# Turning the routing weights by transposes, and another order in the first and the last batch of a fused adaLN, scan and mixture-of-experts kernel

## The edit

Three things change. TensorE turns the routing weights over with four transposes in place of four matmuls against the identity. VectorE makes the zero experts' product of the first batch at pair 14 in place of pair 11. In the last batch, `weigh` and the high part of pairs 13 and 14 come one pair after their SiLU, and those of pair 15 right behind it.

```diff
 # ScalarE, experts()
-                    if p >= LEAD or has_prev:
+                    if not has_next and p == PAIRS - 1:
+                        high_part(q - 1, (p - 1) % 4)
+                    elif p >= LEAD or has_prev:
                         high_part(q - LEAD, (p - LEAD) % 4)
+                    if not has_next and p == PAIRS - 2:
+                        high_part(q - 1, (p - 1) % 4)
...
             experts(B - 1, 1, True, False, False)
-            for q in range(B * PAIRS - LEAD, B * PAIRS):
-                high_part(q, q % 4)
+            high_part(B * PAIRS - 1, (PAIRS - 1) % 4)
 # VectorE, experts()
-                    if p >= LEAD:
+                    if not has_next and p == PAIRS - 1:
+                        weigh(q - 1, p - 1, c)
+                    elif p >= LEAD:
                         weigh(q - LEAD, p - LEAD, c)
...
-                    if p == (4 if has_prev else 11):
+                    if p == (4 if has_prev else 14):
                         zero_experts(c, par)
...
                     if has_prev or p != LEAD:
                         take_up(q, p)
+                    if not has_next and p == PAIRS - 2:
+                        weigh(q - 1, p - 1, c)
+                    if not has_next and p == PAIRS - 1:
+                        weigh(q, p, c)
...
             experts(B - 1, 1, True, False, False)
-            for p in range(PAIRS - LEAD, PAIRS):
-                weigh((B - 1) * PAIRS + p, p, B - 1)
 # TensorE, prepare_weights()
                 for j in range(NT):
-                    done = mm(bank[0:E_R + 1, PREP_B, j * P:(j + 1) * P], weight[:, j, 0:E_R + 1], ident[:, 0:P], start=True, stop=True)
+                    done = nc.tensor.transpose(bank[0:E_R + 1, PREP_B, j * P:(j + 1) * P], weight[:, j, 0:E_R + 1], ident[:, 0:P])
                 done.then_inc(weight_mm, 1)
```

## The computation

```python
logits = x @ classifier_weight.T
scores = jax.nn.softmax(logits, axis=-1)
_, topk_idx = jax.lax.top_k(scores + e_score_correction_bias[None, :], K)
topk_w = jnp.take_along_axis(scores, topk_idx, axis=1) * SCALE
w_full = jnp.zeros((T, E_T), jnp.float32).at[jnp.arange(T)[:, None], topk_idx].add(topk_w)
zero_w = w_full[:, E_R:].sum(axis=-1, keepdims=True)
out0 = x * zero_w
routed_w = w_full[:, :E_R].T
def body(out, xs):
    Wgu, Wd, we = xs
    gate, up = jnp.split(x @ Wgu.T, 2, axis=-1)
    y = jax.nn.silu(gate) * up @ Wd.T
    return (out + we[:, None] * y, None)
out, _ = jax.lax.scan(body, out0, (gate_up_proj[:E_R], down_proj, routed_w))
```

## Baseline

| | before |
|---|---|
| median of 3 runs | 402.62 us (400.87 to 406.24) |
| the profiled execution | 402.35 us, span 400.6 us |
| TensorE matmul busy | 377.0 us, 94% of the span |
| VectorE busy | 283.6 us, 71% |
| ScalarE busy | 247.1 us, 62% |
| GpSimd busy | 249.6 us, 62% |
| mean granted TensorE clock | 0.984 |

### Profiler output for the unedited kernel

How to read it: one execution, slowest core, us unless ns; L and a number is a source line. 1 busy time by engine, 2 the same in 40 slices (tenths; PEclk the granted TensorE clock), 3 DMA queues, 4 the chain that set the end, 5 groups by cost and what they waited for, 6 DMA issues and landing times.

```text
span 400.6 us, 6271 instructions
## 1 busy us (share of the span) xinstructions
PE 377.0 (94%) x1810; PEld 291.2 (73%) x1810; DVE 283.6 (71%) x767; ACT 247.1 (62%) x466; POOL 249.6 (62%) x285
## 2 busy tenths in 40 slices
PE   8476899999989989999999999999999999999994
PEld 5442487766867867887787878787887787788882
DVE  3999466266598569766967695788569766957663
ACT  3899664447736765756575757557764757555451
POOL 4688756542567567855776576658557856656662
PEclk9959999999999999999999999999999999999998
DMA  8991000000770992694179329904981694199201
GB/s 201 164 192 24 1 2 0 2 0 26 212 164 19 193 215 56 156 212 86 35 175 211 62 67 218 195 8 106 199 170 28 143 210 101 33 206 211 57 2 27
DMA packets 33931, 43.96 MB, mean 110 GB/s; under 512 B 2845, under 2 KB 16352, under 8 KB 33896
## 3 DMA queue, kind: packets, MB, share of 16 engines
q1 hardware_dynamic: 31704, 42.50, 51.0%
q10 hardware_dynamic: 2192, 1.05, 1.3%
HBM read 40.90 MB, written 2.64 MB: 109 GB/s over the span
## 4 chain that ended last, share of the span: by engine, by line
PE 77%; DVE 8%; ACT 4%; issue 3%; POOL 2%; DMA 1%; POOLq 0%; SPq 0%; DVEq 0%; ACTq 0%
PE bank L1350 21%; PE bank L1352 20%; PE bank L1351 20%; PE bank L1267 2%; PE bank L1346 2%; PE bank L1284 2%; PE bank L1241 1%; PE bank L1261 1%; PE bank L1246 1%; ACT xn_all L603 1%; DVE gu_raw L1076 1%; PE bank L1334 1%; PE bank L1370 1%; DVE stats L763 1%; DVE bank L1062 1%
## 5 line engine op out<-in xcount | busy, mean ns | idle before, releaser
L547 POOL TENSOR_TENSOR act_lo<-gu_raw,act_hi 128x512 fp32r<-128x512 f32 x127 | 165.1, 1305 | 107.7 <-ACT act_hi L703 102.5
L1062 DVE TENSOR_TENSOR bank<-gu_raw,bank 128x512 f32<-128x512 f32 x128 | 88.4, 691 | 69.1 <-ACT gu_raw L710 38.1
L703 ACT ACTIVATE act_hi<-gu_raw 128x512 fp32r<-128x512 f32 x128 | 80.3, 627 | 54.9 <-DVE gu_raw L1076 52.9
L710 ACT ACTIVATE gu_raw<-bank 128x512 f32<-128x512 f32 x128 | 75.7, 591 | 54.3 <-PE bank L1352 54.1
L1350 PE MATMUL bank<-h_hi,w_hi 128*128 128x512 f32 x256 | 104.7, 409 | 1.1 <-DVE gu_raw L1076 1.0
L1352 PE MATMUL bank<-h_hi,w_lo 128*128 128x512 f32 x256 | 101.4, 396 | 0.0
L1351 PE MATMUL bank<-h_lo,w_hi 128*128 128x512 f32 x256 | 101.3, 396 | 0.0
L1350 PEld LDWEIGHTS bank<-h_hi,w_hi 128*128 128x128 f32 x256 | 48.2, 188 | 15.2 <-DVE gu_raw L1076 2.1
L1352 PEld LDWEIGHTS bank<-h_hi,w_lo 128*128 128x128 f32 x256 | 48.2, 188 | 11.5
L1351 PEld LDWEIGHTS bank<-h_lo,w_hi 128*128 128x128 f32 x256 | 48.2, 188 | 9.9
L1350 PE MATMUL bank<-act_hi,w_hi 128*128 128x512 f32 x128 | 51.2, 400 | 2.1 <-DVE gu_raw L1049 1.5
(11 more groups left out here) (165 smaller groups left out, 508.9 us busy)
## 6 DMA issues: line engine op xcount, KB each, us to landing
scan_in<-kept_w SPq DMA_DIRECT2D x16, 512.0 KB, 14.1
route_own<-kept_w SPq DMA_DIRECT2D x16, 512.0 KB, 13.6
x_all<-kept_w SPq DMA_DIRECT2D x14, 512.0 KB, 5.9
rows_room<-kept_w SPq DMA_DIRECT2D x14, 512.0 KB, 10.7
gu_raw<-_L_ffn_gate_up_proj_dram SPq DMA_DIRECT2D x4, 512.0 KB, 9.9
rows_room<-kept_w SPq DMA_DIRECT2D x8, 256.0 KB, 8.1
out_dram<-dn_raw SPq DMA_DIRECT2D x16, 128.0 KB, 2.5
x_all<-in_L_attn_x_dram SPq DMA_DIRECT2D x8, 128.0 KB, 4.7
```

The source lines that it names most:

```text
L547: g.tensor_tensor(act_lo[:, p % 4, :], act4[:, p % 4, :], act_hi[:, p % 4, :].bitcast(F32), ALU.subtract).then_inc(lo_done, 1)
L703: a.activation(act_hi[:, slot, :], act4[:, slot, :], ACT.Identity).then_inc(hi_done, 1)
L710: a.activation(silu_g[:, p % 2, :], bank[:, GATE_B[p % 2], :], ACT.Silu).then_inc(silu_done, 1)
L1062: v.tensor_tensor(bank[:, UP_B[p % 4], :], silu_g[:, p % 2, :], bank[:, UP_B[p % 4], :], ALU.mult).then_inc(gated_done, 1)
```

## Forecast, written ahead of the run

TensorE was taken to bound the expert batches; 3.8 us for batches 2 to 7, 0.6 for the first batch, 0.8 for the moved product and 0.7 for the tail summed to 5.9 us less: 396.7 us, range 394.3 to 400.3.

## On the chip

Change in run time: -1.3%.

| | before | after |
|---|---|---|
| median | 402.31 us (400.63 to 406.24, 6 runs) | 396.99 us (396.4 to 398.12, 6 runs) |
| the profiled execution | 402.35 us, span 400.6 us | 396.4 us, span 394.7 us |

The ratio is 0.9866 with a 95% interval of 0.984 to 0.9893: 1.3% faster, 5.3 us between the medians, clear of the noise and inside the range that was forecast. The ratios leave out slow executions, of which there is one, 406.51 us at a mean clock of 0.969, among the seven of the kernel before whose median of 402.07 us stands in the last two experiments (401.86 us without it).

What follows compares the result with a forecast made beforehand.

Steps and rivals of the forecast that it cites:

- TensorE bounds the expert batches: Expert batches: TensorE is busy 94% of the span, so an instruction leaving its stream is worth its full time.
- 0.63 us less for each of batches 2 to 7, 3.8 us together: Routing weights' turn, batches 2 to 7: four transposes replace eight half products, 0.36 us in place of 0.99.
- The first batch's turn stands in the chain, 0.6 us: First batch: the shorter turn also shortens the chain from weights to first weighing, 0.6 us less.
- Batch 1's turn counts nothing: Batch 1: no gain, since its weights are copied out 4 us after the product starts, ScalarE waiting behind VectorE.
- 0.8 us from moving the zero experts' product: First batch: the product delays weighings ahead of the copy of batch 1's weights; moving it gives 0.8 us back.
- the 3.0 us wait for the broadcast: Batch 1: VectorE waits 3.0 us for the return of the weights, stored right after their copy.
- the 1.5 us wait of TensorE: At the first leave of the down bank: TensorE waits 1.5 us after VectorE's wait for batch 1's weights.
- 0.7 us from the tail: Last batch: without the lead, GpSimd's low part of pair 14 starts about 0.7 us earlier, 0.7 us less.
- The last SiLU: Last batch: it comes 0.6 us later behind a high part.
- The strongest way to the other side: Short turn gives nothing back, TensorE meets VectorE's lag sooner, later SiLU stretches the tail by 0.6 us: 403.2 us.
- the 33-column load: In front of the routing weights' turn: it stays, so in the opposing case the short turn gives nothing back.
- a sum of 5.9 us: Whole kernel: total saving forecast from batches 2 to 7, the first batch's turn, the moved product and the tail.

Runs made afterwards that it cites:

- the last two experiments: Transposes for batches 2 to 7 alone, and the turn's matmuls made twice, each against the kernel before: 398.63 us and 408.09 us against 402.07.

## Afterwards

### Why the prediction was right in its direction and size, and where its terms were off

The main cause of the measured 5.3 us: the turn of the routing weights takes 0.74 us less of TensorE's stream in each of batches 2 to 7, and TensorE's stream alone sets the time there. With transposes alone the kernel took 398.45 us against 402.57; the distance from one batch's output to the next fell from 37.66 to 37.69 us to 36.93 us in the four full ones, and by 4.43 us over six. The second part is the tail, 0.71 us in the trace of the changed kernel. These two make 5.1 of the 5.3 us.

Point by point:

- **TensorE bounds the expert batches.** Right. It was busy for 222.63 of the 222.64 us that hold the six turns, and doubling the matmuls of the turn lengthened each interval by 0.86 to 0.88 us, just what the turn itself grew by.
- **0.63 us less for each of batches 2 to 7, 3.8 us together.** Right in mechanism, 0.11 us too small each: 0.74 us and 4.4 us. The estimate went from the start of the turn to the next gate product (0.99 to 0.36 us; 0.35 was measured). It left out the entry, from the last down matmul to the turn, which fell from 0.33 to 0.24 us; the rest is that the matmul behind the turn is followed a little sooner (0.32 for 0.34 us). The Trainium skill, "TensorE: Matmul & The Clock Gate", section Terms, calls the transpose mode four times faster for FP32. The trace shows less for the whole turn here: 0.99 us from its start to the next product became 0.35 us, 2.8 times.
- **The first batch's turn stands in the chain, 0.6 us.** The turn does stand in that chain, but the term was too large. The copy out of its bank started 0.47 us earlier after the first gate product (5.02 us for 5.49). Where TensorE waits for VectorE near 120 us, 0.1 to 0.35 us of that was left in an execution without a drop of TensorE's clock (29.81 us after the first gate product, for 29.94 to 30.16 us in three with matmuls), and 0.50 us in a pair of executions that both had the drop (30.48 for 30.98 us). Nothing of it was left at the first batch's output with transposes alone (62.09 us against 62.13), where the weights of batch 1 landed late in both executions. The times cannot resolve it: with transposes only from batch 2 on, the ratio to before was 0.9895, as with transposes for all.
- **Batch 1's turn counts nothing.** Right: TensorE waited 0.46 us for VectorE right behind it, and from the wait near 120 us to the first batch's output it was 30.61 us with matmuls and with transposes alike.
- **0.8 us from moving the zero experts' product.** This step failed, and on both of its legs. The move brought the copy of batch 1's weights 0.35 us forward in place of 0.9, because a tiny copy of VectorE now fell under a GpSimd instruction and took 0.82 us, for 0.13 (0.81 us in the changed kernel). And the 3.0 us wait for the broadcast and the 1.5 us wait of TensorE were read as fixed properties of the schedule. An execution with the very same code in that stretch had 1.25 us of the first and none of the second. Alone, the move gave 402.12 us against 402.57, a ratio of 0.9989 (0.9967 to 1.001); pairs of traces with a like landing put it at 0.23 to 0.25 us.
- **0.7 us from the tail.** Right: 25.71 us from batch 6's transposes to the end became 25.00, and 24.98 with the tail's edit alone. VectorE's last low part waits 0.96 us in place of 1.68. The last SiLU, which was to come 0.6 us later behind a high part, came 0.5 us later (14.51 us for 14.00 after batch 6's output transposes) and did not decide, but only just: the last high part that hangs on it ends at 386.97 us, GpSimd's last low part at 387.08.
- **The strongest way to the other side** asked that the 33-column load keep the short turn from giving anything, that TensorE then meet VectorE's lag, and that the tail stretch. The second did happen, in the first batch; in batches 2 to 7 there was no lag to meet. The tail became shorter.

So that a sum of 5.9 us came near the 5.3 us measured is a cancellation in part: 0.6 us too little for six turns, and too much for the first two batches. They were to give 1.4 us. By the traces they gave some 0.3 to 0.75 us (0.1 to 0.5 for the turn, 0.23 to 0.25 for the moved product). In the median it is 5.3 less 4.4 and 0.7, or 0.2 us, which is less than the interval can resolve (it is 2.1 us wide).

The 5.9 us between the two profiled spans, equal to the forecast, is partly luck. The profile before had the late landing and its 1.5 us wait, and the profile after, one of the two fastest of six executions, had a drop of the clock and a setup 0.52 us longer.

### What to carry to other kernels

- Where one engine is busy for a whole stretch, price an edit by the start-to-start distance in its stream, from the instruction ahead of it to the one behind it, and count it in full. Ask stretch by stretch: the same shorter turn was worth its full 0.74 us in six batches, a part of it for the first batch, whose turn feeds the chain that VectorE waits for, and nothing for the second, where TensorE only waited longer for VectorE.
- A wait for a DMA in one trace is one draw. Before a change is credited with removing it, look at a second execution of the same code; here the landing moved by 1.7 us with nothing changed in the code ahead of it.
- Moving an instruction changes what its neighbours run beside. Look at what GpSimd does at the new time of each SBUF copy.

### What the runs showed of the hardware that was not expected

**A small copy of VectorE waits for GpSimd's instruction to end.** The timeline of the changed kernel:

```profile
124.07 1.29 POOL L547 TENSOR_TENSOR act_lo<-gu_raw,act_hi 128x512 fp32r<-128x512 f32 x1 [0.85 <-ACT act_hi L703]
...
124.57 0.81 DVE L983 COPY now_mod<-modt 128x2 f32<-128x2 f32 x1
```

GpSimd ends at 125.36, the copy at 125.38. With the product at pair 14 the copy took 0.81 and 0.82 us in two executions; with the product at pair 11, where it starts behind the low part, 0.13 or 0.14 us in all six. The same copy, made for a later batch, falls under GpSimd's low parts before and after the change alike:

```profile
195.40 2.54 POOL L547 TENSOR_TENSOR act_lo<-gu_raw,act_hi 128x512 fp32r<-128x512 f32 x2 [0.35 <-PE bank L1358]
...
197.10 0.86 DVE L983 COPY now_mod<-modt 128x2 f32<-128x2 f32 x1
```

It does so five times in each of the eight profiled executions, takes 0.83 to 0.88 us each time, and ends 0.01 to 0.03 us behind GpSimd's instruction. That one holds the other is inferred from these ends, and no run here took GpSimd's instruction away. The Trainium skill, "SBUF — State Buffer", section Who interferes with whom, says that a copy of VectorE in a mode with two ports and a GpSimd instruction exclude each other on a shared pair of ports, and that whichever starts first keeps it to its end. The trace agrees with the rule: the copy that finds GpSimd idle is the short one, the copy that starts second ends 0.02 us behind GpSimd. That this copy runs in such a mode no trace here shows.

**TensorE's clock drops near 100 us in some executions.** The windows view of after, columns as above:

```profile
40.00:50.00 10.00, 9.07 (x34) 5.01 (x34) 4.30 (x16) 6.30 (x12) 7.39 (x11) 0.83 0.00 1
98.00:100.00 2.00, 2.00 (x5) 1.47 (x5) 1.38 (x2) 1.33 (x4) 0.42 (x1) 0.57 0.24 52
100.00:102.00 2.00, 2.00 (x9) 1.63 (x8) 0.80 (x2) 1.02 (x2) 1.76 (x2) 0.58 0.63 229
102.00:104.00 2.00, 2.00 (x10) 1.64 (x9) 1.14 (x3) 1.33 (x3) 0.52 (x2) 1.00 0.56 198
```

The granted clock was 0.57 and 0.58, the 1.2 GHz level for most of these two stretches, with some of 2.4 GHz. It fell a little after TensorE had waited 0.74 us ahead of the first batch's early products, and was back before 102 us; TensorE was busy for all of the two stretches between. A matmul followed the last one after 0.43 us in place of 0.23. The kernel before had a like wait there, 0.68 us, and no drop. Three of the eight profiled executions had it: the whole change, the one without the moved product, and the one with transposes from batch 2 on, which turns its first two batches' weights by matmuls. Transposes alone did not have it. The same three also had 0.83 between 40 and 50 us, and so had the one with the matmuls made twice, which had no drop at 98 us. In the four with 0.83 between 40 and 50 us the first gate product starts at 90.52 to 91.20 us, in the other four at 89.96 to 90.22 us, so the longer setup of the kernel after goes with its execution and not with the change. The drop near 100 us does not need the transposes of the first two batches, and one execution with transposes alone went without it. With one trace of each kernel, whether the change makes it more frequent is not shown, and its cause stays open. Of the other executions only the mean clock of the whole span is on record: 0.976 to 0.983 in six of the kernel after, 0.973 to 0.986 in nineteen of the kernel before. Some 0.7 us of it were left at the wait for VectorE near 120 us, which ended 30.48 us after the first gate product in the whole change and 29.81 us after it with transposes alone.

In batches 2 to 7 the granted clock is 1.00, the 2.4 GHz level, before and after, with four transposes of the weights between one batch's output and the next: a turn of 0.35 us between full matmuls costs no clock. The Trainium skill, "TensorE: Matmul & The Clock Gate", Part 4, says that the full clock does not engage for the transpose mode; these rows do not show that for transposes as few as these.
